# 125-row transfers issued as 112 and 13 rows, normalized rows remade in the output projection, and the token mean as row products of x

**Profiler page.** How to read it: one execution, slowest core, us unless ns; L and a number is a source line. 1 busy time by engine, 2 the same in 40 slices (tenths; PEclk the granted TensorE clock), 3 DMA queues, 4 the chain that set the end, 5 groups by cost and what they waited for, 6 DMA issues and landing times. The chain is left out here.

```text
span 3544.6 us, 46725 instructions
## 1 busy us (share of the span) xinstructions
PE 2874.9 (81%) x15443; PEld 2020.3 (57%) x15443; DVE 1924.2 (54%) x3884; ACT 1455.4 (41%) x3150; POOL 1117.0 (32%) x1141
## 2 busy tenths in 40 slices
PE   0404876999947995869999698978999889997898
PEld 0201225777645663534444685558777687775776
DVE  6203773477633113569998425652677536775533
ACT  0100003466502542546666425542566435663322
POOL 4777764367103443066665000000000000001210
PEclk9857997999967997989999799999999999999999
DMA  3104765533136995354443265213422044311322
GB/s 101 40 6 126 210 184 173 134 58 64 38 107 201 343 340 158 134 182 140 145 137 90 87 196 112 55 50 123 132 55 65 8 149 108 84 36 37 98 76 77
DMA packets 231423, 413.07 MB, mean 117 GB/s; under 512 B 48860, under 2 KB 146442, under 8 KB 227092
## 3 DMA queue, kind: packets, MB, share of 16 engines
q1 hardware_dynamic: 174532, 273.61, 26.4%
q0 software_dynamic: 56208, 136.40, 14.2%
q10 hardware_dynamic: 448, 0.08, 0.0%
HBM read 318.32 MB, written 95.47 MB: 117 GB/s over the span
## 5 line engine op out<-in xcount | busy, mean ns | idle before, releaser
L875 ACT ACTIVATE at_p<-at_pb,at_max 125x1250 f32<-125x1250 f32 (+4 forms) x320 | 383.5, 1198 | 302.3 <-DVE at_unused L946 273.1
L762 PE MATMUL at_pb<-ident,at_p 125*125 125x125 f32 x2880 | 433.9, 281 | 20.5 <-ACT at_p L875 17.4
L762 PEld LDWEIGHTS at_pb<-ident,at_p 125*125 125x125 f32 x2880 | 391.0, 191 | 82.9 <-ACT at_p L875 23.7
L779 PE MATMUL at_pb<-at_pt,at_v 125*64 125x250 f32 x2880 | 355.8, 384 | 5.2 <-DVE s_t L979 3.0
L1407 PE MATMUL so_ps<-g_got,g_hot 128*125 128x512 f32 x332 | 179.2, 634 | 201.7 <-DMA g_got<-support,g_edges 169.9
L939 DVE TENSOR_REDUCE at_wide<-at_pb 125x1 f32<-125x1024 f32 x240 | 293.5, 1223 | 21.4 <-PE at_pb L745 2.8
L722 PE MATMUL at_pb<-at_s,at_shared 128*128 128x500 f32 (+1 forms) x1152 | 230.2, 362 | 63.6 <-DVE at_shared L898 53.9
L861 ACT ACTIVATE at_pt<-at_pb 125x500 f32<-125x500 f32 (+1 forms) x448 | 232.3, 519 | 95.4 <-PE at_pb L762 91.4
L686 POOL TENSOR_TENSOR s_t<-s_t,at_all 128x500 f32<-128x500 f32 (+1 forms) x36 | 45.0, 1250 | 671.5 <-DVE s_t L979 651.1
L722 PEld LDWEIGHTS at_pb<-at_s,at_shared 128*128 128x128 f32 x1152 | 197.0, 195 | 96.4 <-issue 54.3
L779 PEld LDWEIGHTS at_pb<-at_pt,at_v 125*64 125x64 f32 x2880 | 188.6, 137 | 103.9 <-issue 14.5
(11 more groups left out here) (305 smaller groups left out, 5542.1 us busy)
## 6 DMA issues: line engine op xcount, KB each, us to landing
w_ring<-in_L_ffn_w SPq DMA_DIRECT2D x128, 512.0 KB, 11.0
at_shared<-k_parts SPq DMA_DIRECT2D x64, 312.5 KB
ml_w<-in_mlp_w SPq DMA_DIRECT2D x64, 256.0 KB
k_parts<-at_shared SPq DMA_DIRECT2D x64, 250.0 KB, 3.1
q_parts<-at_shared SPq DMA_DIRECT2D x64, 250.0 KB, 2.9
h_edges<-em_both SPq DMA_DIRECT2D x11, 1024.0 KB, 4.3
g_h<-h_edges SPq DMA_DIRECT2D x11, 1024.0 KB, 5.5
at_shared<-q_parts SPq DMA_DIRECT2D x32, 312.5 KB
```

Of the source, the lines that this page charges most:

```text
L762: ins = pe.transpose(pturn[0:TN, g % 2, TN * (t % 4):TN * (t % 4) + TN], p[:, u % 2, TN * t:TN * t + TN], c.ident[0:TN, 0:TN])
L779: ins = pe.matmul(pout[side:side + 64, 0:2 * TN], v[:, t, 2 * j + h, :], p_t[:, q % 2, t, :], start=(t < 2), stop=(t >= keys[u] - 2))
L875: act.activation(p[:, t % 2, 0:w], score[t % 2][0:TN, 0:w], ACT.Exp, bias=neg_max[:, t:t + 1], accum_out=total[:, t:t + 1]).then_inc(exp_d ...
```

**Starting point.**

| what | value |
|---|---|
| median of 3 runs | 3545.56 us (3540.73 to 3550.62) |
| the profiled execution's own time | 3546.62 us |
| its span | 3544.6 us |
| busy: TensorE, VectorE, ScalarE, GpSimd | 2874.9, 1924.2, 1455.4, 1117.0 us |
| mean granted TensorE clock | 0.917 of full speed |
| DRAM traffic | 413.07 MB, mean 117 GB/s |
| SyncE's last wait, for the last output store | 7.1 us |
| one f32 product instruction over 512 columns (L1407, two to a product) | 634 ns mean |

**Task.**

```python
def _layernorm(x, axis=-1, eps=1e-05):            # between the parts, no weights
    m = jnp.mean(x, axis=axis, keepdims=True)
    v = jnp.var(x, axis=axis, keepdims=True)
    return (x - m) / jnp.sqrt(v + eps)
...
x = x + L0_ffn(_layernorm(x))                     # the block normalizes its input again,
...                                               # and adds the input itself to its output
x = x + L1_ffn(_layernorm(x))
# in L1_ffn, with x the layer's input (already normalized once):
pooled = x.mean(axis=1)                           # mean over the 1250 tokens
h = jax.nn.gelu(pooled @ router_w1.T + router_b1, approximate=False)
route = jax.nn.softmax(h @ router_w2.T + router_b2, axis=-1)
idx_s = jnp.argmax(route[:, :K], axis=-1)         # which expert's weights are used
idx_t = jnp.argmax(route[:, K:], axis=-1)
...
x = x + fused                                     # the residual is the once-normalized input
```

**Change tried.** Every transfer of 125 rows that it touches is issued twice, for rows 0 to 111 and for rows 112 to 124, and the waits count both. `normalize` no longer makes or stores y: it keeps the rate and the shift of the first normalization in SBUF (`keep`), and `out_tokens` loads x and remakes y on ScalarE. The token mean becomes products of each tile's rate column with x, interleaved with the transposes, plus the sum of the shifts.

```diff
+MOST = 112
+
+def in_two(dst, src):
+    return (dst[0:MOST], src[0:MOST]), (dst[MOST:TN], src[MOST:TN])
...
 def normalize
-                    sp.dma_start(tiles_of(x_out), x[:, :, :]).then_inc(stored, 16)
+                    for to, of in in_two(tiles_of(x_out), x[:, :, :]):
+                        sp.dma_start(to, of).then_inc(stored, 16)
...
-                    sp.dma_start(tiles_of(last_out), z[:, :, :]).then_inc(stored, 16)
+                    for to, of in in_two(tiles_of(last_out), z[:, :, :]):
+                        sp.dma_start(to, of).then_inc(stored, 16)
-                if first_out is not None:
-                    sp.wait_ge(y_made, NT)
-                    sp.dma_start(tiles_of(first_out), y[:, :, :]).then_inc(stored, 16)
...
+                if router:
+                    own.mark(dve.tensor_reduce(shifts[:, :], shift, AX, ALU.add))
+                    dve.tensor_scalar(weight[:, :], first, c.mean_col[0:TN, :], None, ALU.mult).then_inc(weighed, 1)
+                    own.join()
+                    own.mark(dve.tensor_scalar(spread[:, :], c.iota[0:TN, 0:128], 0.0, shifts[:, :], ALU.mult, ALU.add))
...
                 if router:
+                    own.join()
                     dve.wait_ge(pool_sum, 1)
-                    dve.tensor_copy(pooled[:, :], ps[:, BANKS, 0:DC]).then_inc(pool_ready, 1)
+                    dve.tensor_copy(mean[:, :], ps[0:1, BANKS, :]).then_inc(mean_out, 1)
+                    dve.wait_ge(pool_turned, 1)
+                    dve.tensor_copy(pooled[:, :], ps[:, BANKS + 1, 8:8 + DC]).then_inc(pool_ready, 1)
...
-                if double:
-                    act.wait_ge(scaled, 1)
-                    for i in range(NT):
-                        act.activation(y[:, i, :], x[:, i, :], ACT.Identity, bias=shift[:, i:i + 1], scale=first[:, i:i + 1])\
-                            .then_inc(y_made, 1)
...
                     ins.then_inc(turned, 1)
+                    if router and n < NT:
+                        if n == 0:
+                            pe.wait_ge(weighed, 1)
+                        ins = pe.matmul(ps[0:1, BANKS, :], weight[:, n:n + 1], x[:, n, :], start=(n == 0), stop=(n == NT - 1))
+                        if n == NT - 1:
+                            ins.then_inc(pool_sum, 1)
                 if router:
-                    for i in range(NT):
-                        pe.wait_ge(y_made, i + 1)
-                        for k in range(DC):
-                            ins = pe.matmul(ps[:, BANKS, k:k + 1], y[:, i, 128 * k:128 * k + 128], c.mean_col[0:TN, :],
-                                            start=False, stop=(i == NT - 1 and k == DC - 1))
-                    ins.then_inc(pool_sum, 1)
+                    pe.wait_ge(mean_out, 1)
+                    for k in range(DC):
+                        pe.matmul(ps[:, BANKS + 1, 8 + k:9 + k], mean[:, 128 * k:128 * k + 128], c.ident[0:1, 0:1],
+                                  start=True, stop=False)
+                        ins = pe.matmul(ps[:, BANKS + 1, 8 + k:9 + k], spread[:, :], c.mean_col[0:TN, :], start=False, stop=True)
+                    ins.then_inc(pool_turned, 1)
...
 def out_tokens
-                sp.dma_start(res[:, 0:4, :], tiles_of(residual_d)[:, 0:4, :]).then_inc(res_in, 16)
-                sp.dma_start(res[:, 4:NT, :], tiles_of(residual_d)[:, 4:NT, :]).then_inc(res_in2, 16)
+                for to, of in in_two(res[:, 0:4, :], tiles_of(before_d)[:, 0:4, :]):
+                    sp.dma_start(to, of).then_inc(res_in, 16)
+                for to, of in in_two(res[:, 4:NT, :], tiles_of(before_d)[:, 4:NT, :]):
+                    sp.dma_start(to, of).then_inc(res_in2, 16)
...
             def _(act):
                 high(act)
+                for i in range(NT):
+                    act.wait_ge(res_in if i < 4 else res_in2, 32)
+                    act.activation(res[:, i, :], res[:, i, :], ACT.Identity, bias=keep[:, 1, i:i + 1], scale=keep[:, 0, i:i + 1])\
+                        .then_inc(normed, 1)
...
 in the same way in two: the edge arrays in place_edges, x and support in FirstLayer, part in route_tokens and mlp, nodes in
 combine_and_edges, and out in mlp:
-                            sp.dma_start(tiles_of(out_d)[:, i, :], res[:, i, :]).then_inc(stored, 16)
+                            for to, of in in_two(tiles_of(out_d)[:, i, :], res[:, i, :]):
+                                sp.dma_start(to, of).then_inc(stored, 16)
```

More of the change, by code:

```diff
@@ L132, in _, with normalize @@
             own.join()
-def normalize(nc, c, x, x_out=None, first_out=None, last_out=None, double=False, targets=(), router=None):
+def normalize(nc, c, x, x_out=None, last_out=None, keep=None, targets=(), router=None):
     with ExitStack() as ctx:
@@ L145, in normalize @@
         z = sb("ln_z", [TN, NT, D])
-        y = sb("ln_y", [TN, NT, D]) if double else None
+        double = keep is not None
         stats = sb("ln_stats", [TN, NT, 6])
         mv = sb("ln_mv", [TN, NT, 2])
-        root, first, second, shift = (sb(f"ln_{n}", [TN, NT]) for n in ("root", "first", "second", "shift"))
+        root, second = (sb(f"ln_{n}", [TN, NT]) for n in ("root", "second"))
+        first, shift = (keep[:, 0, :], keep[:, 1, :]) if double else (sb("ln_first", [TN, NT])[:, :], None)
         ps = ctx.enter_context(nc.psum_tensor(f"ln_ps_{nc.next_id()}", [128, 8, 512], F32))
@@ L163, in normalize @@
             top, pad, idx = sb("ro_top", [1, 2, 8]), sb("ro_pad", [1, 2, 8]), sb("ro_idx", [1, 2, 8], U32)
[L164 to L168, removed]
+            shifts, weight, spread = sb("ro_shifts", [TN, 1]), sb("ro_weight", [TN, NT]), sb("ro_spread", [TN, 128])
+            mean = sb("ro_mean", [1, D])
+        with stage(nc, "own", "var", "rooted", "normed", "turned", "act_copied", "dve_copied", "stored",
+                   "router_in", "weighed", "pool_sum", "mean_out", "pool_turned", "pool_ready", "h_sum", "h_ready", "l_sum", "shifted", "exps") as (
+                block, own_s, var, rooted, normed, turned, act_copied, dve_copied, stored, router_in, weighed,
+                pool_sum, mean_out, pool_turned, pool_ready, h_sum, h_ready, l_sum, shifted, exps):
             @block.sync
@@ L176, in _ @@
                 if x_out is not None:
-                    sp.dma_start(tiles_of(x_out), x[:, :, :]).then_inc(stored, 16)
-                    n += 16
+                    for to, of in in_two(tiles_of(x_out), x[:, :, :]):
+                        sp.dma_start(to, of).then_inc(stored, 16)
+                    n += 32
                 if last_out is not None:
                     sp.wait_ge(normed, NT)
-                    sp.dma_start(tiles_of(last_out), z[:, :, :]).then_inc(stored, 16)
-                    n += 16
-                if first_out is not None:
-                    sp.wait_ge(y_made, NT)
-                    sp.dma_start(tiles_of(first_out), y[:, :, :]).then_inc(stored, 16)
-                    n += 16
+                    for to, of in in_two(tiles_of(last_out), z[:, :, :]):
+                        sp.dma_start(to, of).then_inc(stored, 16)
+                    n += 32
                 if n:
@@ L208, in _ @@
                 if router:
-                    dve.memset(nil[:, :], 0.0).then_inc(nil_made, 1)
                     own.mark(dve.memset(pad[:, :, :], -1.0))
@@ L218, in _ @@
                 dve.wait_ge(rooted, 1)
-                own.step(dve.reciprocal(first[:, :], root[:, :]))
+                own.step(dve.reciprocal(first, root[:, :]))
                 rate = first
                 if double:
-                    own.mark(dve.tensor_tensor(root[:, :], mv[:, :, 1], first[:, :], ALU.mult))
-                    dve.scalar_tensor_tensor(shift[:, :], mv[:, :, 0], -1.0, first[:, :], ALU.mult, ALU.mult).then_inc(scaled, 1)
+                    own.mark(dve.tensor_tensor(root[:, :], mv[:, :, 1], first, ALU.mult))
+                    own.mark(dve.scalar_tensor_tensor(shift, mv[:, :, 0], -1.0, first, ALU.mult, ALU.mult))
                     own.join()
-                    own.step(dve.tensor_tensor(root[:, :], root[:, :], first[:, :], ALU.mult))
+                    own.step(dve.tensor_tensor(root[:, :], root[:, :], first, ALU.mult))
                     dve.tensor_scalar(root[:, :], root[:, :], EPS, None, ALU.add).then_inc(var, 1)
@@ L229, in _ @@
                     own.step(dve.reciprocal(second[:, :], root[:, :]))
-                    own.step(dve.tensor_tensor(second[:, :], second[:, :], first[:, :], ALU.mult))
+                    own.step(dve.tensor_tensor(second[:, :], second[:, :], first, ALU.mult))
                     rate = second
+                if router:
[3 more added lines that the diff above has]
+                    own.mark(dve.tensor_scalar(spread[:, :], c.iota[0:TN, 0:128], 0.0, shifts[:, :], ALU.mult, ALU.add))
                 for i in range(NT):
@@ L238, in _ @@
                 if router:
+                    own.join()
                     dve.wait_ge(pool_sum, 1)
```

(81 more changed lines are left out.)

**Predicted.** Where the change acts, the prediction took stages to be bound by SyncE's wait for 125-row stores to land, not by an engine. Its terms summed to 48 us saved, so 3497 us, 8 times in 10 between 3480 and 3513.

**After the run.** Run time went down by 1.7%.

The changed kernel takes 3483.03 us, median of 4 runs (3481.58 to 3487.66), against 3543.38 us for the kernel before in the same comparison (4 runs, 3540.73 to 3550.62): ratio 0.9829, 95% interval 0.9811 to 0.9847, about 60 us less. The profiled execution took 3487.66 us at a span of 3485.9 us. TensorE is busy for nearly as long as before (2867.0 us against 2874.9) at nearly the same mean granted clock (0.914, and 0.923 to 0.924 in the other three runs, against 0.917): most of the time came out of idle stretches.

What follows compares the result with a forecast made beforehand.

Steps and rivals of the forecast that it cites:

- 112 rows spread over the engines, 125 do not: Assumption for 125-row transfers: 112 rows spread over the DMA engines as well as 128 do, and 125 do not.
- 2500 KB in 9 to 13 us: Split transfers of a 2500 KB array: predicted to land in 9 to 13 us, against the z store's 21.3 us.
- 22 us in layer 0's first normalization: Layer 0's first normalization: y store gone, x store hidden, so 22 of VectorE's 23.91 us idle time go.
- 10 us for the z store: Stage storing the twice-normalized z: its store, 21.3 us alone on the queues, shortens by about 10 us.
- 3 us in the router's stage, though a wait of 27.3 us was dropped: Router's stage: y store and router's chain end together, so only the chain's loss counts, a gain of 3 us.
- 6 us in the MLP, 3 us at the end: MLP: about 6 of TensorE's 7.89 us standing behind output stores go; the last store's 7.1 us lose 3.
- 4 us at the start: Edge arrays at the start: their 9.17 us of wait lose 4 us.
- The other split loads are off the path: nothing: Remaining split loads and stores: claimed to be off the path, gaining nothing.
- Remaking y in the output projection costs nothing: Output projection: remaking y on ScalarE hides under its products, costing nothing.
- A lower clock for a TensorE that rests less: TensorE's 2874.9 us: less rest, lower clock, 1% is 29 us, about 3556 us with rate unchanged; slower had chance 0.01.

**Why the prediction was right, and where its terms were off.**

The prediction was 3497 us, between 3480 and 3513; the time is 3483.03 us, inside the range by 3 us at its lower end. The main cause is the split: a 2500 KB array of 125 rows moved at 127 GB/s over about 5 of 16 DMA engines (mean busy share 0.33), and as 112 and 13 rows at 297 GB/s over nearly all (0.95). With the split alone the kernel took 3496.18 us, about 49 us less than before; with the rest of the change alone, whole transfers, it took 3520.72 us, about 25 us less. The dropped y store is the store of the once-normalized rows. Together the two give 60 us and not 74, because in layer 0's first normalization both remove the same wait: from the stage's 43.0 us the split alone leaves 27.3, the dropped y store alone 22.5, both 20.1.

- **112 rows spread over the engines, 125 do not.** This was assumed, and is now shown. The same kernel with pieces of 64 and 61 rows took 3761.64 us, and while its 61-row piece ran alone the DMA share was 0.07 at 26 GB/s, one engine. The Trainium skill, page "DMA: Bandwidth & Descriptors", section "Why a DMA increments its semaphore by 16 and not by 1", states the rule: the number of engines is the largest one up to 16 that divides the slowest dimension of both access patterns, so 5 for 125, 16 for 112, 13 for 13 and one for 61; the trace agrees for 125, 112 and 61 rows, with shares of 0.33, 0.95 (112 and 13 rows together) and 0.07, and no run shows 13 rows by themselves. The Trainium skill, in the same page's section "Rules for kernel authors", calls two transfers to disjoint partition halves not worth it, as both halves already use all 16 engines. For 125 rows that premise fails, and the wait for z fell from 21.3 to 9.8 us.
- **2500 KB in 9 to 13 us.** Right: the wait for z is 9.8 us and for an x store 9.9 us at the most.
- **22 us in layer 0's first normalization.** Right: 22.9 us (43.0 to 20.1). The x store, issued as the stage begins at 519.0 us, has landed by about 530 us (1.00 us of issuing and a wait of 9.9 us at the most), about 8 us before VectorE is done.
- **10 us for the z store.** 11.5 us in the wait itself, and 11.2 us in the stretch from the first attention to the start of `route_tokens`, which ends with that store.
- **3 us in the router's stage, though a wait of 27.3 us was dropped.** Right in size: the stretch of layer 1's graph sum and router lost 3.4 us, and 4.0 us with the rest of the change alone, while the split alone, which brought the y store's wait there down to 9.7 us, moved it by 0.1 us. The wait ended together with the router's own chain, so only the chain counted. The forecast's own figures leave 1.4 us (17.07 less 12.7 and 3), so its 3 us needed part of the new products to hide between the transposes; measured from the first transpose to the pooled mean, 27.3 us became 23.1, of which 3.3 turn the mean. The 80 short products of 17.07 us became 20 of 512 columns, of which the first two pairs took 1.87 and 1.86 us and the later ones 1.02. The difference goes with TensorE's granted clock, 0.50 (its lower level, 1.2 GHz) around the slow pairs and 1.00 (2.4 GHz) from 1962 us on; the 80 short products before ran at 0.50 from 2005 to 2022 us, though TensorE shows as busy all along. The timeline of the changed kernel shows a slow and a fast pair:

```profile
1954.35 1.87 PE L303 MATMUL ln_ps<-x_sb,ro_weight 125*1 125x512 f32 x2
...
1959.91 1.02 PE L303 MATMUL ln_ps<-x_sb,ro_weight 125*1 125x512 f32 x2
```

- **6 us in the MLP, 3 us at the end.** Both mis-sized, 8.3 us (90.1 to 81.8) and 4.7 us (17.9 to 13.2). TensorE's stop behind the output stores fell by 7.0 us, from 7.89 to 0.88, although twelve issues stand there now instead of six; they took SyncE 5.08 us against 5.30. The term left out what the stop did to the clock: while TensorE stood, its granted clock fell from 1.00 to 0.50, and the twelve products behind the stop took 4.24 us at a mean clock of 0.67, where they now take 2.96 us at 1.00. The 7.0 us and these 1.3 us are the 8.3. The wait for the last output store fell from 7.1 to 2.3 us.
- **4 us at the start.** Mis-sized the other way: 2.6 us. The ten issues for five arrays come one after another, and the last pair ends at 8.58 us instead of 6.29. From there the data is used 5.4 us later instead of 10.3, so the issues took back 2.3 us of the 4.8 that the faster transfer gave.
- **The other split loads are off the path: nothing.** This step failed. Routing and experts became 5.7 us shorter, 3.9 us with the split alone and none without it (357.7 against 357.5). Of the 5.7 us, 3.3 come ahead of the experts' first product, in `route_tokens`: GpSimd's additions of x to the sums wait for a 125-row load, which arrived 28 us after its issue before and 15 us after. Nothing waits for those additions in that stretch, but they run beside VectorE, and VectorE's operations on the masks, with two inputs each, are slower while they do. Before, GpSimd's 14 us stood over the one-hot masks (`rt_hot`, `rt_both`):

```profile
1058.75 14.43 POOL L1519 TENSOR_TENSOR x_sb<-x_sb,rt_part 125x512 f32<-125x512 f32 x10 [101.69 <-DMA rt_part<-x]
...
1060.31 3.57 DVE L1598 TENSOR_TENSOR rt_hot<-iota,rt_expert 125x640 bf16<-125x640 f32 x2
1063.91 1.44 DVE L1600 TENSOR_TENSOR rt_both<-rt_hot 125x640 bf16<-125x640 bf16 x1
```

  After, they are over by the time the masks are made:

```profile
1006.52 14.25 POOL L1548 TENSOR_TENSOR x_sb<-x_sb,rt_part 125x512 f32<-125x512 f32 x10 [76.75 <-DMA rt_part<-x]
...
1021.53 1.56 DVE L1627 TENSOR_TENSOR rt_hot<-iota,rt_expert 125x640 bf16<-125x640 f32 x2
1023.12 0.49 DVE L1629 TENSOR_TENSOR rt_both<-rt_hot 125x640 bf16<-125x640 bf16 x1
```

  These three operations alone are 3.0 us shorter, 2.0 us instead of 5.0. The other kernels bear the overlap out as the cause. With the rest of the change alone, whole transfers, GpSimd's pass stood over the masks again, and they took 5.0 us. With the split alone it did not, and they took 2.0 us. With pieces of 64 and 61 rows, where the load arrived late and the pass began over 30 us behind the masks, they took 2.0 us as well. The gain is not free: the pass now stands over two earlier VectorE operations with two inputs, which take 1.16 and 1.24 us instead of 0.83 and 0.82. The other 2.4 us lie behind the experts' first product, where the split alone changed 0.1 us, and their cause is open. The same step left out the stretch up to layer 0's first normalization, whose loads of x and stores of `support` are split too: it became 2.1 us shorter, 3.0 with the split alone and 0.8 with the rest of the change alone, and which transfer it was is open.
- **Remaking y in the output projection costs nothing.** Right: the stretch from the expert numbers to the MLP, three attentions with the second output projection, is 1267.0 us against 1266.5.
- **A lower clock for a TensorE that rests less**, the way to a slower end, did not come: 2867.0 us busy at 0.914 against 2874.9 us at 0.917, and 0.923 to 0.924 in the other three runs of the changed kernel, where seven runs of the kernel before had 0.904 to 0.918. In the MLP it went the other way, as the stop that was shortened is where the clock had fallen. That way's 3556 us comes out only from the profiled execution's 3546.62 us; from the median of 3545.56 us it is 3555.

The terms sum to 48 us, and the spans of the two traces differ by 58.7 us. The excess is the routing and experts (5.7), the MLP and the end (4.0), the 2.1 us ahead of layer 0's first normalization, and small errors of both signs. A stretch longer by 1.7 us, from the experts' gated sum to layer 1's first edge load, goes against it; with the split alone it moved by 0.4 us, and its cause is open.

**What to carry to other kernels.**

Where a stage ends on a transfer, look at the DMA share of that stretch before blaming bandwidth: a share of 0.33 or 0.07 with only one transfer out means few engines, and the number of rows decides how many. Cut an awkward number of rows into pieces that divide well; a cut at 64 and 61, which left the 61 rows to one engine, cost 279 us against 112 and 13. When two remedies remove the same wait, as here the faster store and the dropped store did, add their gains only after asking which wait ends next.

**What the hardware showed that was not expected.**

- One DMA engine moved 25 to 26 GB/s, whether five ran (127 GB/s) or one (26 GB/s), and about 16 together gave 297 GB/s, under 16 times that.
- Twelve issues of 112 and 13 rows held SyncE's queue no longer than six of 125 (5.08 us against 5.30 us). The weight issues behind them took 0.38 to 0.61 us, where behind the 125-row stores they had taken 0.88 to 2.31 us.
- A VectorE operation with two inputs took 1.43 to 1.44 us with a pass of GpSimd beside it (in two kernels), and 0.49 us without one (in three).
- TensorE's granted clock fell from 1.00 to 0.50 while it stood for 7.89 us, and the twelve products behind the stop took 4.24 us instead of 2.96. It was also 0.50 while TensorE did 80 products of one column back to back, 17 us in which it shows as busy.
